# A fused transformer layer on eight cores: one PSUM eviction changes its engine, and the Q projection enters attention in pairs

**Profile.** One profiled execution on the slowest core, in us unless ns is written; L12 is line 12 of the kernel. 1 busy time (PEld: TensorE's weight loads), 2 busy tenths in 40 slices (PEclk: granted clock), 3 DMA queues, 4 the chain that ended last, 5 costly groups with the idle time before them and its releaser, 6 DMA issues.

```text
span 4571.8 us, 53259 instructions; the slowest of 8 cores (4517.6 to 4571.8 us)
## 1 busy us (share of the span) xinstructions
PE 3277.6 (72%) x16530; PEld 1536.4 (34%) x16530; DVE 2028.9 (44%) x3577; ACT 1683.6 (37%) x1960; POOL 91.7 (2%) x70
## 2 busy tenths in 40 slices
PE   3444545456887877878878778777759997249999
PEld 3444444442322222222222222222214443224444
DVE  4555454540266565665656656777720001310000
ACT  2333332330256565565646556676710000300000
POOL 0000000000000000000000000000000000000000
PEclk8777676778999998999999999888879998579999
DMA  6444444426521211212112120000067775715774
GB/s 179 136 137 140 130 131 135 140 76 54 47 19 10 19 11 18 19 10 19 16 13 19 10 19 1 1 1 1 1 94 137 149 143 138 160 31 118 144 146 105
DMA packets 259089, 328.71 MB, mean 72 GB/s; under 512 B 145920, under 2 KB 216704, under 8 KB 249472
## 3 DMA queue, kind: packets, MB, share of 16 engines
q0 software_dynamic: 211008, 106.96, 19.6%
q1 hardware_dynamic: 47808, 218.33, 15.5%
HBM read 398.66 MB, written 33.55 MB: 95 GB/s over the span
## 4 chain that ended last, share of the span: by engine, by line
PE 43%; DVE 32%; DMA 10%; issue 8%; ACT 4%; DVEq 1%; SPq 0%; ACTq 0%; POOL 0%; POOLq 0%
PE qps L634 11%; PE y2ps L1009 10%; DVE at_tp L300 9%; DVE stats L461 6%; DMA xsst<-xkv 6%; PE vps L553 5%; DVE at_sacc L323 4%; PE at_sps L242 3%; PE yps L711 3%; DVE at_tq L307 3%; DVE at_tr L308 3%; PE ptx L506 3%; PE kps L567 3%; PE at_ppv L282 3%; DVE at_sinvb L199 2%
## 5 line engine op out<-in xcount | busy, mean ns | idle before, releaser
L265 ACT ACTIVATE at_uring<-at_sps,bias 128x1024 bf16<-128x1024 f32 x896 | 945.7, 1115 | 42.5 <-DVE at_tp L300 30.8
L282 PE MATMUL at_ppv<-at_uring,Vs 128*128 128x512 bf16 x2304 | 706.1, 389 | 328.8 <-DVE at_uring L295 320.9
L242 PE MATMUL at_sps<-qT,kTs 128*128 128x512 bf16 x2304 | 698.4, 386 | 122.8 <-ACT at_uring L260 51.4
L300 DVE TENSOR_TENSOR at_tp<-at_uring 128x512 bf16<-128x512 bf16 x1152 | 489.7, 425 | 310.8 <-ACT at_uring L260 188.7
L553 PE MATMUL vps<-wkvbf,xnTq 128*128 128x128 bf16 x2048 | 225.0, 307 | 498.7 <-ACT Vs L576 483.0
L634 PE MATMUL qps<-xnT,wqbf 128*128 128x512 bf16 x2048 | 534.8, 427 | 52.6 <-DMA wqbf<-wq 43.1
L711 PE MATMUL yps<-xnT,qT 128*128 128x512 bf16 x2048 | 448.8, 382 | 54.3 <-issue 47.9
L1009 PE MATMUL y2ps<-ws,xnT 128*128 128x512 bf16 x2048 | 452.5, 379 | 2.6 <-DVE h_wT L966 2.6
L199 DVE RECIPROCAL at_sinvb<-at_sden 128x512 f32<-128x512 f32 x64 | 214.6, 3353 | 524.3 <-ACT at_sden L193 524.3
L282 PEld LDWEIGHTS at_ppv<-at_uring,Vs 128*128 128x128 bf16 x2304 | 214.5, 97 | 637.1 <-issue 400.2
L242 PEld LDWEIGHTS at_sps<-qT,kTs 128*128 128x128 bf16 x2304 | 161.4, 98 | 660.6 <-issue 647.7
(11 more groups left out here) (99 smaller groups left out, 2081.3 us busy)
## 6 DMA issues: line engine op xcount, KB each, us to landing
xst<-xkv SPq DMA_DIRECT2D x64, 2048.0 KB, 9.6
wqbf<-wq POOLq DMA_DIRECT2D x32, 1024.0 KB, 14.7
xnT<-wo POOLq DMA_DIRECT2D x8, 4096.0 KB, 37.9
ws<-wbT POOLq DMA_DIRECT2D x8, 4096.0 KB, 34.3
xsst<-xkv SPq DMA_DIRECT2D x64, 256.0 KB, 4.5
x2scr<-x2st SPq DMA_DIRECT2D x64, 256.0 KB, 2.5
x2rd<-x2scr SPq DMA_DIRECT2D x8, 2048.0 KB, 13.1
x2r<-x2scr SPq DMA_DIRECT2D x64, 256.0 KB, 4.7
```

The costliest lines, as they stand in the source:

```text
L242: ins = t.matmul(sps[bi % 2][:, (jj - j0) * 512:(jj - j0 + 1) * 512], kT[:, jj * 128:(jj + 1) * 128], qslice(g, k), start=True, stop=True)
L265: ins = s.activation(u_t(gj, b), sps[bi % 2][:, 0:b * 512], AF.Exp, bias=bias10[:], scale=SCALE)
L282: ins = t.matmul(ppv[ei % 2][:], V[:, jj * 128:(jj + 1) * 128], u_t(gj0 + jj), start=(jj == 0), stop=(jj == nj - 1))
L300: e = ev_v(lambda v, pi=pi, jj=jj, gj0=gj0: v.tensor_tensor(tp[pi][:], u_t(gj0 + jj), u_t(gj0 + jj + 1), OP.add), [exp_ev[jj // 2]])
```

**Starting point.**

| what | before |
|---|---|
| time, median of 3 runs | 4588.71 us (4569.23 to 4776.34) |
| the profiled execution: its own time / span of its slowest core | 4573.35 us / 4571.8 us |
| spans of the 8 cores | 4517.6 to 4571.8 us |
| busy share: TensorE / VectorE / ScalarE | 72% / 44% / 37% |
| chain that ended last, by engine | TensorE 43%, VectorE 32%, DMA 10%, issue 8%, ScalarE 4% |

**Computes.**

```python
def _L0_attn_ref(x, wq, wk, wv, wo):
    B, T, C = x.shape                              # 1, 8192, 4096
    q = (x @ wq).reshape(B, T, N_HEADS, HEAD_DIM)
    k = x @ wk                                     # one head, 128 wide
    v = x @ wv
    scores = jnp.einsum('bqhd,bkd->bhqk', q, k) * scale
    scores = jnp.where(causal[None, None], scores, -jnp.inf)
    probs = jax.nn.softmax(scores.astype(jnp.float32), axis=-1).astype(x.dtype)
    out = jnp.einsum('bhqk,bkd->bqhd', probs, v).reshape(B, T, C)
    return out @ wo
...
x = L0_attn_x
x = x + _L0_attn_ref(_layernorm(x, axis=-1), L0_attn_wq, L0_attn_wk, L0_attn_wv, L0_attn_wo)
x = x + _L0_ffn_ref(_layernorm(x, axis=-1), L0_ffn_W_base, L0_ffn_b_base, L0_ffn_W_router, L0_ffn_lora_A, L0_ffn_lora_B)
```

**Patch.** The second half of the `ptx` eviction goes to ScalarE, behind the first half, where VectorE did it alongside. Each call of the filler ahead of an attention step emits two halves of the Q projection and not one, so that the 48 halves stand ahead of the first 24 steps, two by two.

```diff
-            def em_teB(v, r4=r4):
-                return v.tensor_copy(
+            def em_teB(s, r4=r4):
+                return s.copy(
                     xnTq[:].rearrange("q (c n) -> q c n", c=NCHUNK)[:, 16:32, r4 * 128:(r4 + 1) * 128],
                     ptx[:].rearrange("q (c n) -> q c n", c=NCHUNK)[:, 16:32, :])
             ev_teA = sched.event("scalar", em_teA, waits=wtev)
-            ev_teB = sched.event("vector", em_teB, waits=wtev)
+            ev_teB = sched.event("scalar", em_teB, waits=[ev_teA])
...
             kT, V, qT, qT, tri01, biasv, bias10, ones_sq, qready=qready,
-            filler=q_emit_half)
+            filler=lambda: (q_emit_half(), q_emit_half()))
```

**Outcome.** Run time went down by 2.8%.

The changed kernel takes 4448.14 us (median of 9 runs), the kernel before 4578.97 us (10 runs, taken again beside it). The ratio is 0.9715, with a 95% interval of 0.9679 to 0.9752. The ratio leaves out runs in which one die ran at a visibly lower clock than the other; both medians contain some of them.

The account below looks back on a forecast made before the run. The prediction saw no full engine in the first stage, where engines take turns, and VectorE's additions bounding the rest of attention. 4573 - 135 + 20 gives about 4460 us; it forecast 4465 us, 8 times in 10 between 4420 and 4530.

Parts of the forecast that it names:

- the order on VectorE: First stage: statistics no longer stand behind an eviction on VectorE and run during the transposes; about 2.7 us less a block.
- the pairs: Attention: the second Q projection half of a step costs 7.8 us against 7.0 for a single one; 20 us more.
- that term: First stage: 56 blocks gain 2.7 us each, 8 blocks that spill lose 2 us each; 135 us less.
- spill blocks: First stage, every eighth block: VectorE's spill to xnT waits for two ScalarE copies, statistics queue behind it; about 2 us worse.
- way to the other side: x arrives too late, so the first stage keeps its time, while the pairs cost 2 us each; 4620 us.

**Why the prediction was right.**

**The main cause: the order on VectorE, right.** The prediction said that the first stage is a chain of engines that take turns, and that moving the second half of the `ptx` eviction to ScalarE frees the next block's statistics from standing behind an eviction. The first stage became 147.4 us shorter (1018.2 to 870.8 us, mean of the cores), and this is the main cause of the 2.85%. That it is the order and not the engine was shown in both directions, with the pairs in place in both kernels: with the copy back on VectorE but queued behind the statistics the stage ended at 688.3 us and the kernel took 4246.72 us; with the copy on ScalarE and the statistics made to wait for it, the stage ended at 1219.9 us and the kernel took 4837.54 us, in a single run. The chosen engine even costs something: two copies of 1.87 us in a row where 1.87 and 1.23 us used to run side by side. The Trainium skill, page "PSUM — Partial Sum Buffer", section "Engine vs sequencer instructions", says that the queues of ScalarE and VectorE are strictly first in, first out; the trace of the kernel before agrees: the statistics lacked x for only 18.4 us of the whole run, but started as VectorE's copy ended (a copy at 503.26 us for 1.23 us, the statistics at 504.40), and ScalarE waited 316.0 us for their results.

**The size of that term: 135 us forecast, 147 measured.** The forecast took 2.7 us from each ordinary block and gave back 2 us in each of the eight blocks that spill to xnT. The waits measure it in sum: ScalarE's idle time ahead of the logarithm fell from 316.0 to 57.3 us, of which the second eviction fills 119.4 us; 139.3 us remain. The spill blocks were close to the forecast: there VectorE's spill still stands ahead of the statistics, and the logarithm waits 4.93 us, with a second eviction of 1.87 us on ScalarE besides; before, it waited 4.2 to 4.5 us without that eviction. That is 2.3 to 2.7 us worse where 2 us were forecast. Seven such waits and the first two blocks' 22.7 us make up the 57.3 us. Two terms were missing and partly cancel: TensorE's matmuls of the stage got 14.2 us shorter on the slowest cores, 19.3 us on the mean of all, and the first K product came about 10 us later because its weights landed later.

**The pairs: 20 us forecast, about 30 measured, a cost as said.** The argument was that a single half of the Q projection costs an attention step 7.0 us, less than its own time, since VectorE's tail runs under it, and that a second half has no tail to cover and costs 7.8 us. Over all step sizes a first half added 6.7 us and a second 7.9 us, so the mechanism held, and 24 pairs come to 24 x 1.2 = 29 us: the difference of two nearly equal costs was sized too small. From the first score matmul to the last reciprocal attention went from 2149.3 to 2172.2 us; with the eviction alone it was 2150.2 us, and with the pairs alone 2174.0 us. That stretch leaves out the halves ahead of the first step, which are two in place of one. From the last K product to the last reciprocal it is 2308.8 us with the eviction alone and 2339.3 us with both edits, 30.5 us. Against the kernel before (2314.9 us) it is 24.4 us, mostly because there the Q projection started 27.9 us behind the last K product and not 23.4. The wait for the single PSUM bank probably makes up most of the cost: with both edits TensorE waited 40 times for ScalarE's copy out of it, 33.3 us in all, and with the eviction alone 16 times, 13.6 us; the 24 more waits are 19.7 us. This was not shown by an experiment, as no kernel with a second bank was run. The pairs are a loss that the other edit hides: the profiled execution took 4400.6 us with the eviction alone and 4448.1 us with both. Of these 47.5 us some 30 are the pairs; the first stage, the same program in both, was 6.5 us longer in the second of these executions.

**The way to the other side did not open.** The prediction named x arriving too late for the quicker pace. The kernel after waited 36.5 us for x ahead of its statistics, before 18.4 us, and this was not on the path: ScalarE's remaining idle time ahead of the logarithm is accounted for by the spill blocks and the first two blocks. The faster variant with the copy behind the statistics pulled 200 GB/s through its first stage, where the change needs 156; there the waits for x reached 57.0 us.

**The rest.** Output projection, router and linear layer kept their time: 1205.1 us from the last reciprocal to the last matmul before, 1206.5 us after. The forecast of 4465 us lies 0.4% above the measured 4448 us. That closeness is in part luck: the first stage gave 12 us more than forecast and the pairs cost some 10 us more.

**What to carry to other kernels.**

Where engines take turns, look at what stands ahead of an instruction in its own engine's queue, and not only at what it waits for: work whose input has long been there can be held up by a copy that waits for another engine. Reorder before you move: putting the copy behind the independent work, on the same engine, brought 330 us in the first stage (1018.2 to 688.3 us) where moving it to the other engine brought 147. And work that fills a gap is worth its place only while the gap lasts: here a second piece in the same gap was paid in full, 7.07 us, plus 0.82 us of waiting for the single buffer between them.

**What the runs showed of the hardware that was not expected.**

TensorE's granted clock in the first stage was lower the longer the engine stood still between bursts. One stretch from the first K products to the end of the stage for each kernel (columns: stretch, its length, busy us and instructions of PE, PEld, DVE, ACT and POOL, granted clock, DMA share, GB/s). With the statistics made to wait for ScalarE's second copy:

```profile
71.00:1220.00 1149.00, 499.05 (x4941) 463.55 (x4939) 415.38 (x669) 415.78 (x408) 0.00 (x0) 0.64 0.33 108
```

The kernel before:

```profile
71.00:1020.00 949.00, 469.39 (x4928) 440.05 (x4928) 482.68 (x727) 299.09 (x345) 0.00 (x0) 0.72 0.41 129
```

The kernel after:

```profile
71.00:870.00 799.00, 451.22 (x4943) 425.46 (x4941) 410.25 (x667) 409.98 (x407) 0.00 (x0) 0.80 0.49 156
```

With the copy on VectorE behind the statistics:

```profile
71.00:690.00 619.00, 406.71 (x4904) 378.35 (x4902) 476.75 (x724) 294.06 (x343) 0.00 (x0) 0.87 0.54 200
```

For the same work, TensorE's idle time ahead of the V products that ended with ScalarE's copy was 649.9, 483.0, 347.8 and 136.0 us in these four kernels, the granted clock 0.64, 0.72, 0.80 and 0.87, and its busy time 499, 469, 451 and 407 us. Each is a mean over the two levels, 1.2 and 2.4 GHz. So a wait that is taken out of such a chain can pay a second time: the matmuls behind it get shorter. The V products show it best. In the kernel before, the 32 matmuls of one took 3.57 us behind a wait of 7.73 us, at a granted clock of 0.50, which is the level of 1.2 GHz. With the copy on VectorE behind the statistics, two V products in a row, each behind a wait of 2.85 us, took 3.55 us at 0.50 and 1.95 us at 1.00:

```profile
491.30:494.60 3.30, 3.30 (x32) 3.30 (x33) 1.34 (x2) 2.09 (x2) 0.00 (x0) 0.50 0.47 149
503.00:504.90 1.90, 1.89 (x32) 1.72 (x32) 1.90 (x3) 1.79 (x1) 0.00 (x0) 1.00 0.03 9
```

The wait alone therefore does not decide the level. In the block ahead of the first of these two TensorE had run a V product and transposes, in the block ahead of the second a V product, a K product and transposes. Nor is the clock the same from one execution to the next: in the same stretch of the kernel with the pairs alone, whose first stage and waits are those of the kernel before, it was 0.76 and not 0.72, and TensorE was busy for 457 us and not 469. The Trainium skill, page "TensorE: Matmul & The Clock Gate", section "Part 1: The HAM clock gate (the "warmup" mystery)", says that the idle state is the throttled one, at 1.2 of 2.4 GHz, and that activity releases it; the order of the four granted clocks agrees with that.
